# Vision tower on one core: the second patch tile in rounded passes, first weights on two queues, a new order of ScalarE's roundings

### What does this kernel compute?

```python
patches = _patchify(x)                                # 16 images x 36 patches x 768
proj = jnp.einsum('bnk,dk->bnd', patches, W) + b      # 768 -> 256
cls = jnp.broadcast_to(class_token, (B, 1, proj.shape[-1]))
out = jnp.concatenate([cls, proj], axis=1) + pos_embedding
# then: attention over windows, its softmax, Wo; router, top 2 of 8 experts, two layers each, gelu between
```

### What does the change do?

The first two pieces of the patch weights were sent from ScalarE's queue; now 32 of their 128 rows go on the queue of the patches. Tile 1 joins the tiles in rounded passes: ScalarE makes its high part before it copies the selector rows, VectorE its low part before the split of the embedding rows. There are nine warm-up products instead of eight, and three more stand between tile 0 and tile 1. The four roundings of the value weights, which stood together behind the copy of the first transposed tile, are spread: two ahead of the third tile's square root, one behind the third copy of h, one behind the second transposed copy.

```diff
-WARM_UP = 8
-SPLIT = 2
+WARM_UP = 9
+KEEP_WARM = 3
+SPLIT = 1
...
                 sp.dma_start(patches_sb[:, 0, cs, :], patches[:, 0, cs, :]).then_inc(patch0_in[i], 16)
+                sp.dma_start(wT_sb[0:32, cs, :], wT[0:32, cs, :]).then_inc(wT_in[i], 16)
...
-            for t in range(SPLIT, NT):
+            for t in range(SPLIT + 1, NT):
                 pool.wait_ge(split_hi_ready, t - SPLIT + 1)
...
-                act.dma_start(wT_sb[:, cs, :], wT[:, cs, :]).then_inc(wT_in[i], 16)
+                act.dma_start(wT_sb[32:128, cs, :], wT[32:128, cs, :]).then_inc(wT_in[i], 16)
...
-            act.wait_ge(emb_in, 32)
-            act.activation(sel_r[:, :], sel_sb[:, :], ACT.Copy).then_inc(sel_ready, 1)
...
+            high_patches(1)
+            act.wait_ge(emb_in, 32)
+            act.activation(sel_r[:, :], sel_sb[:, :], ACT.Copy).then_inc(sel_ready, 1)
             high_patches(2)
             high_patches(3)
...
             copy_h(0)
             copy_h(1)
+            weight_high(0)
+            weight_high(1)
             std_of(2)
             copy_lnT(0)
-            for k in range(V_PIECES):
-                weight_high(k)
             copy_h(2)
+            weight_high(2)
             std_of(3)
             copy_lnT(1)
+            weight_high(3)
             weight_high(V_PIECES)
...
-                dve.wait_ge(wT_in[i], 16)
+                dve.wait_ge(wT_in[i], 32)
...
+            dve.wait_ge(split_hi_ready, 1)
+            dve.tensor_tensor(split_lo[:, 0, :, :], patches_sb[:, SPLIT, :, :], split_hi[:, 0, :, :].bitcast(f32),
+                              ALU.subtract).then_inc(split_lo0_ready, 1)
             dve.wait_ge(emb_in, 32)
...
-                        pe.wait_ge(wT_in[c // (PC // 2)], 16)
+                        pe.wait_ge(wT_in[c // (PC // 2)], 32)
...
-                    pe.wait_ge(split_lo_ready, t - SPLIT + 1)
+                    if t == SPLIT:
+                        pe.wait_ge(split_lo0_ready, 1)
+                    else:
+                        pe.wait_ge(split_lo_ready, t - SPLIT)
...
             for _ in range(WARM_UP):
+                mm(bank[7][:, :], zeros_bf[:, 0:128], zeros_bf[:, :], start=True, stop=True)
+            embed(0)
+            for _ in range(KEEP_WARM):
                 last = mm(bank[7][:, :], zeros_bf[:, 0:128], zeros_bf[:, :], start=True, stop=True)
             last.then_inc(warm_mm, 1)
-            embed(0)
             for t in range(1, NT):
                 embed(t)
```

More of the change, by code:

```diff
@@ L200, in build @@
         sums_in = [sem(f"sums_in{i}") for i in range(3)]
-        v_grouped, wT_hi_ready, wT_lo_ready, split_hi_ready, split_lo_ready = sems(
-            "v_grouped wT_hi_ready wT_lo_ready split_hi_ready split_lo_ready")
+        v_grouped, wT_hi_ready, wT_lo_ready, split_hi_ready, split_lo0_ready, split_lo_ready = sems(
+            "v_grouped wT_hi_ready wT_lo_ready split_hi_ready split_lo0_ready split_lo_ready")
         V_ORDER = [(0, 0), (1, 0), (0, 1), (1, 1)] + [(t, half) for t in range(2, NT) for half in range(2)]
```

### What did one profiled run look like?

The page is one execution under the profiler, slowest core; times in us unless marked ns, Lnnn a source line. Parts: engine busy times, 40 slices in busy tenths (PEclk is TensorE's granted clock), DMA queues, the critical chain, the costliest instruction groups (busy, mean ns, idle before and its releaser), DMA issues.

```text
span 190.0 us, 4309 instructions
## 1 busy us (share of the span) xinstructions
PE 182.2 (96%) x1607; PEld 165.8 (87%) x1607; DVE 114.9 (60%) x282; ACT 109.7 (58%) x377; POOL 84.0 (44%) x80
## 2 busy tenths in 40 slices
PE   7999999999998999998999999999999999999991
PEld 2788887899878888887899999999899999999990
DVE  0736755500257777788667679976457566656653
ACT  3158683266586666667948244544957665865700
POOL 1087969496031333345531033122315765487600
PEclk9999999999999999999999999999999999999997
DMA  5999926846500000039210078995009899411323
GB/s 180 371 409 411 340 55 183 187 101 246 197 3 0 0 3 0 5 110 343 67 78 14 0 263 260 388 373 175 5 0 339 243 359 311 140 24 21 83 68 128
DMA packets 18204, 30.81 MB, mean 162 GB/s; under 512 B 1630, under 2 KB 13621, under 8 KB 18091
## 3 DMA queue, kind: packets, MB, share of 16 engines
q1 hardware_dynamic: 17120, 29.03, 45.4%
q0 software_dynamic: 672, 0.59, 2.4%
q10 hardware_dynamic: 392, 0.92, 1.5%
HBM read 26.31 MB, written 1.80 MB: 148 GB/s over the span
## 4 chain that ended last, share of the span: by engine, by line
PE 82%; ACT 8%; DVE 5%; DMA 2%; issue 1%; DVEq 1%; ACTq 0%
PE bank L1284 15%; PE bank L1028 12%; PE bank L1300 12%; PE bank L1127 8%; ACT e_sb L526 7%; PE bank L1005 7%; PE bank L1168 4%; PE bank L1108 4%; PE bank L957 3%; PE bank L1093 2%; DMA patches_sb<-patches 2%; DVE neg_max L713 2%; PE bank L988 1%; PE bank L1081 1%; PE bank L1150 1%; PE bank L1313 1%
## 5 line engine op out<-in xcount | busy, mean ns | idle before, releaser
L526 ACT ACTIVATE e_sb<-bank,neg_max 111x111 f32<-111x111 f32 (+1 forms) x96 | 31.6, 352 | 14.1 <-DVE neg_max L713 14.0
L384 POOL TENSOR_TENSOR e_sb<-e_sb,row_inv 111x444 f32<-111x444 f32 (+1 forms) x24 | 20.0, 844 | 36.7 <-DVE row_inv L732 36.7
L1284 PE MATMUL bank<-xe_sb,w 128*128 128x93 f32 x256 | 29.8, 275 | 0.0
L1284 PEld LDWEIGHTS bank<-xe_sb,w 128*128 128x128 f32 x256 | 29.2, 192 | 0.0
L416 POOL TENSOR_TENSOR w_lo<-w,w_hi 128x1024 fp32r<-128x1024 f32 x8 | 21.6, 2700 | 12.2 <-ACT w_hi L579 6.5
L1028 PE MATMUL bank<-lnT_hi,w_hi 128*128 128x296 f32 x64 | 20.7, 324 | 1.2 <-DVE qT_sb L746 0.7
L579 ACT ACTIVATE w_hi<-w 128x1024 fp32r<-128x1024 f32 x16 | 16.0, 1050 | 8.8 <-PE bank L1300 8.8
L526 ACT ACTIVATION_READ_ACCUMULATOR e_sb<-bank,neg_max 111x1 f32 (+1 forms) x96 | 20.7, 216 | 0.0
L618 ACT ACTIVATE bank<-bank,b_sb 128x93 f32<-128x93 f32 x64 | 15.7, 312 | 6.8 <-PE bank L1284 6.8
L1028 PE MATMUL bank<-lnT_hi,wqk_lo 128*128 128x296 f32 x64 | 19.2, 299 | 0.0
L1028 PE MATMUL bank<-lnT_lo,w_hi 128*128 128x296 f32 x64 | 19.1, 298 | 0.0
(11 more groups left out here) (160 smaller groups left out, 456.1 us busy)
## 6 DMA issues: line engine op xcount, KB each, us to landing
w<-w SPq DMA_DIRECT2D x16, 1024.0 KB, 7.4
patches_sb<-patches SPq DMA_DIRECT2D x4, 384.0 KB, 7.5
w_raw<-wv SPq DMA_DIRECT2D x1, 1024.0 KB, 10.4
w_raw<-wq SPq DMA_DIRECT2D x1, 1024.0 KB, 13.3
w_raw<-wk SPq DMA_DIRECT2D x1, 1024.0 KB, 16.0
wo_sb<-wo SPq DMA_DIRECT2D x1, 1024.0 KB, 18.4
wT_sb<-wT ACTq DMA_DIRECT2D x2, 384.0 KB, 4.7
b_sb<-b SPq DMA_DIRECT2D x1, 744.0 KB
```

What stands on the lines that cost most here:

```text
L384: pool.tensor_tensor(e, e, row_inv[0:n, g % 2, b, :].unsqueeze(2).to_broadcast([n, 4, n]), ALU.mult).then_inc(norm_ready, 1)
L526: act.activation(e_sb[0:n, g % 2, b, j, 0:n], score_bank(g, b)[0:n, j * W3:j * W3 + n], ACT.Exp, bias=neg_max[0:n, g % 2, b, j:j + 1], acc ...
L1284: last = mm(bank[UP_BANKS[q]][:, k * CAP:(k + 1) * CAP], w1_sb[e][:, c, hc * 128:(hc + 1) * 128], xe_sb[:, c, e, :], start=c == 0, stop=c ...
```

### What were the times without the change?

| | |
|---|---|
| time, median of 3 runs | 191.6 us (191.6 to 191.66) |
| profiled execution, own time | 191.79 us |
| span of the profile, mean granted clock | 190.0 us, 0.994 |
| TensorE busy | 182.2 us (96%) |
| VectorE, ScalarE, GpSimd busy | 114.9, 109.7, 84.0 us |
| chain that ended last, by engine | PE 82%, ACT 8%, DVE 5%, DMA 2% |

### What was expected?

The prediction took TensorE as the bound from 5.13 us on. Its terms, +0.45 (ScalarE's order) - 0.15 (tile 1) = +0.3 us, gave 191.9 us, range 191.1 to 192.5; faster 0.2, same 0.4, slower 0.4.

### What happened to the run time?

The kernel now needs 1.1% more time.

The changed kernel takes 193.77 us (193.37 to 194.26) against 191.63: 1.0113 times the kernel before, 95% interval 1.0083 to 1.0142. The profiled execution took 193.37 us, with a span of 191.3 us at a mean granted clock of 0.997.

A forecast was written before the change was run, and what follows sets the result against it.

The forecast's parts named there:

- sharing the first weight pieces: First patch-weight pieces on two queues: same bytes through engines already full, put at zero, plus or minus 0.3 us.
- Tile 1 in rounded passes: TensorE's tile 1 products: 2.77 us against about 3.16 raw, gain 0.1 to 0.4, held by the wait; 0.15 in the sum.
- the three products that keep the clock: Extra TensorE products between tile 0 and tile 1: estimated to add about 0.64 us.
- ScalarE's new order: Two value-weight roundings ahead of the third tile's square root: TensorE stalls about 0.45 us at the fourth tile's transposes.
- The end of the fourth normalise: End of the chain from ScalarE's roundings: near 21.3 us instead of 20.48, while TensorE wants it at about 20.85.
- The way to a faster kernel: Ninth warm-up product and kept clock speed tile 0; tile 1 ends 0.8 us sooner, later stall shrinks, giving 191.1 us.

### Why was the prediction wrong?

The prediction gave 191.9 us with a range up to 192.5; the kernel takes 193.77.

**The main cause.** Cutting the patch weights by rows, 32 of 128 in one transfer and 96 in the other, lowered the rate of all transfers in flight. Between 4 and 8 us they moved 252 GB/s instead of 370, with the transfer engines busy throughout in both kernels; a packet of 3 KB took 206 ns on average instead of 136. The second weight piece was there at 8.30 us instead of by 6.44, TensorE stood still for 1.01 us in the middle of tile 0, and the second patch tile landed at 9.42 us. Four runs carry this. The kernel before with nothing but that cut went to 193.50 us, against 191.93 on the same chip, at 245 GB/s. The changed kernel with whole weights on one queue went back to 192.35 us on that chip, at 362 GB/s. Cut by chunk, with all 128 rows in every transfer and the same two queues, it moved 350 GB/s and took 192.50 us. Cut by rows with all weights on one queue it moved 293 GB/s and took 194.46 us, worse than the change itself (193.31 on the same chip). So the loss of rate goes with the cut by rows, on one queue or on two. Whether the small part, the large part or the place of the rows does it, and what happens to a packet meanwhile, stays open.

**The step that failed.** The prediction said that sharing the first weight pieces moves the same bytes through engines that are already full, and put it at zero, plus or minus 0.3 us. The bytes were the same, but the rate was taken as fixed, and it was not. The trace before gave a hint: the rate dips to 313 GB/s between 7 and 8 us, while the 39-row tables for the embedding are in transit, with the engines as busy as ever. In the profiled executions this term is worth 0.85 us of the 1.41 by which the first value product moved: it came at 22.46 us, and at 21.61 with whole weights, where 21.05 was the start before. In another execution of the changed kernel, where TensorE also took about twice as long for each half of tile 0, the first value product came another 0.85 us later.

The Trainium skill's page "DMA: Bandwidth & Descriptors", section "Rules for kernel authors", says that two transfers to disjoint halves of the rows share the same sixteen engines and advises one transfer of 128 rows. The traces agree with the advice and go beyond it: the two parts were not only no faster, the rate of all transfers fell by a third. The Trainium skill's page "SBUF — State Buffer", section "Door 1: The DMA port swizzle", says that 32 rows starting at row 0 reach 8 of the 16 ports into the memory, and all 128 reach 16. That would fit a crowd at few ports, but no run here shows a port.

**Tile 1 in rounded passes.** The prediction counted a gain of 0.15 us, with tile 1 landing at 8.3 us, one rounding and 2.13 us of products ending at 11.3. With whole weights and the old order of ScalarE the first value product came at 21.35 us, 0.30 later than before, at a time of 192.13 us, which cannot be told from the kernel before (ratio 0.9968 to 1.0020). The tile landed at 8.44 us, the rounding took 0.84 and the first of its products started 0.10 after it, at 9.38; the position product behind them, the first of the rows that TensorE adds to the tile, started at 11.69 us against 11.39. The estimate of 11.3 had the landing 0.14 too early and nothing for the hand-over or for the first product of a chain, which is slower. The raw form started as soon as TensorE was free of tile 0; the rounded form starts a rounding after the landing, and with whole weights TensorE stood idle for 0.42 to 0.47 us even behind the three products that keep the clock. Those three took 0.65 us, as forecast; what tile 1 does without them no run shows.

**ScalarE's new order.** The wait was foreseen in the right place and its size was off. The prediction had a stall of 0.45 us at the fourth tile's transposes; with whole weights they took 0.78 us with the new order and 0.66 with the old one, a stall of 0.12. The end of the fourth normalise was forecast for 21.3 us and came at 21.36 there, but that is luck: two errors cancel. The chain from the third tile's square root to that end took 4.16 us (17.20 to 21.36), not the 4.4 that the prediction added up, and it started 0.3 us later than forecast, because the copy of h ahead of it waits for tile 1, which was late (15.88 us against 15.45 before). TensorE came 0.44 us later to these transposes for the same reason, 21.08 against 20.64. Tile 1 delayed both sides alike. What made the stall small is the chain, 0.24 us shorter than forecast, and a forecast start that was itself about 0.1 too late. The times alone, 192.35 against 192.13 us with overlapping intervals, do not settle this term.

**The sum.** Of the 1.41 us in the profiled executions, 0.85 come from the cut by rows, 0.30 from tile 1 in its new form, 0.12 from the order on ScalarE; the 0.14 left are a tile 1 that landed that much later in the run with the new order than in the run with the old one. The medians differ by more, 2.14 us. Of that, about 0.23 lie outside the span, where no row shows them: the time less the span is 1.77 to 1.89 us in all kernels without patch weights on the patches' queue and 2.01 to 2.12 in all with them. The rest is in the main that the profiled execution was the fastest of four, with spans from 191.3 to 192.2 us. Behind the first value product nothing changed: 168.8 to 169.0 us remained in each of the eight traces. The way to a faster kernel that the prediction named, tile 0 at full pace from its start with tile 1 done 0.8 us sooner, did happen in the profiled execution (1.53 us for each half) and was lost in the wait for weights between the halves. It could not have won 0.8: at that pace the 24 raw instructions take 6.12 us, and before they took 6.32.

### What carries over to other kernels?

Where the transfer engines are full, cut a load along the row's own bytes and not across the 128 rows: here transfers of 32 and 96 rows lowered the rate of everything else in flight. A busy transfer engine says nothing on its rate, so read the GB/s beside the busy share. Before a stage is made shorter, look for what starts it: here a tile that waits for its landing and a rounding won nothing from faster products. Compare the time less the span too: a cost can lie outside the span.

### What did the runs show of the hardware that was not expected?

- Packets of 3 KB that started between 4 and 8 us took 136 ns on average in the kernel before, 206 ns in the changed kernel, 211 ns in the kernel before with the cut by rows alone, 176 ns with all row parts on one queue, and 138 ns with whole weights, at a busy share of 1.04 to 1.07 in all five. Taken by microsecond, the means were 121 to 161 ns before and 183 to 240 ns after. Packets of 1.5 KB, in transfers that were not cut, went from 65 to 95 ns with the change.
- Patch weights on the patches' queue add about 0.23 us to the time outside the span, whether cut by rows or by chunk. Why stays open.
- The pace of TensorE can halve with no mark in the record. Six weight loads of tile 0 took 1.16 us in one execution of the changed kernel and 2.21 us in another, and the granted clock reads 1.00, its level of 2.4 GHz, in both stretches. Ahead of them the nine warm-up products took 4.02 us in the first of these, 0.45 each, against 0.22 us for each of the three products behind tile 0 (0.65 us on the chain). The Trainium skill's page "TensorE: Matmul & The Clock Gate", Part 1, warns that trace events of the clock gate have been seen to be unreliable on this chip; these rows fit that. What halved the pace in one execution and not in the other stays open: TensorE's loads had stood idle for 1.71 us ahead of the 2.21 us and for 1.53 us ahead of the 1.16 us, and in the kernel before with the cut alone 2.13 us ahead of 2.21, but in the kernel with all row parts on one queue they stood idle for 2.02 us and then took 1.16 us.
